# Attention per head in 32-row groups of TensorE over four PSUM banks, P times V at the start of the step

## What was changed

The scores and P times V are computed head by head. Head r of a group of four has rows 32r to 32r+31 as its operands' partitions and a bank of its own (banks 2 to 5), and the four heads of a group follow one another in the instruction stream. k_cur and v_cur no longer hold zeros between heads; a head's 77 keys are padded to 96 (KJ is 3 chunks of 32), and v_cur has one column of ones per head (VW is 33). Per tile the scores become 48 matmuls of 77 columns (12 of 308 before), P times V 144 of 33 columns (36 of 132 before); four mask matmuls of 308 columns stay and now open the banks, ahead of the wait for q. P times V moves to the start of the step, ahead of the q projection. On VectorE the normalisation goes to the start of the step, and other work changes places; a quantisation has one small instruction less (result_scale is left out of scales), and its division has another form. ScalarE copies o_h earlier and takes the exponentials in another order. The down projection goes to bank 6. On the DMA queue the transpose of h_h[1] now comes behind that of the second probabilities, and the load of x_in behind the transpose of o_h; keys are loaded in one transfer, values in 12. TIES_DOWN changes from 1 + 2^-22 to 1 - 2^-22. The core of the diff:

```diff
     GW = GH * KEYS
-    PC = -(-GW // P)
-    VW = P + GH
-
-    V_BLOCKS = [(c, h, max(c * P, h * KEYS), min((c + 1) * P, (h + 1) * KEYS)) for c in range(PC)
-                for h in range(GH) if max(c * P, h * KEYS) < min((c + 1) * P, (h + 1) * KEYS)]
+    KJ = -(-KEYS // DK)
+    KW = KJ * DK
+    VW = DK + 1
+    V_LOADS = 16 * KJ * GH
     TILES = BATCH * SEQ // P
...
         rows_ps = bank[0:2]
-        down_ps = bank[4]
-        score_ps = [psum[:, 2:4, :], psum[:, 5:7, :]]
-        pv_ps = psum[:, 5:7, :].rearrange("p a (b w) -> p (a b) w", b=2)
+        head_ps = bank[2:6]
+        score_ps = psum[:, 2:6, 0:GROUPS * KEYS].rearrange("p r (g k) -> p r g k", g=GROUPS)
+        pv_ps = psum[:, 2:6, 0:GROUPS * VW].rearrange("p r (g w) -> p r g w", g=GROUPS)
+        down_ps = bank[6]
         q_bank = o_bank = bank[7]
+        quarter = [slice(r * DK, (r + 1) * DK) for r in range(GH)]
         wqT = sb("wqT", [P, 2, KC, D], BF16)
...
         wdT = sb("wdT", [P, 2, IC, D], BF16)
-        k_cur = sb("k_cur", [P, 2, GROUPS, GW], BF16)
-        v_cur = sb("v_cur", [P, PC, 2, GROUPS, VW], BF16)
+        k_cur = sb("k_cur", [P, 2, GROUPS, KEYS], BF16)
+        v_cur = sb("v_cur", [P, 2, GROUPS, KJ, VW + 1], BF16)
         ident = sb("ident", [P, P])
...
-        probs = sb("probs", [P, HEADS, KEYS])
-        p_h = sb("p_h", [P, 2, 2, GROUPS // 2, PC * P], BF16)
-        ph_room = sb("ph_room", [P, 2 * (GROUPS * PC + IC) * P], BF16)
-        pT = ph_room[:, 0:2 * GROUPS * PC * P].rearrange("p (a s g c t) -> p a s g c t", a=2, s=2, g=GROUPS // 2, c=PC)
-        hT_room = ph_room[:, 2 * GROUPS * PC * P:]
+        probs = sb("probs", [P, HEADS, KW])
+        p_h = sb("p_h", [P, 2, 2, KJ, GROUPS // 2 * P], BF16)
+        ph_room = sb("ph_room", [P, 2 * (GROUPS * KJ + IC) * P], BF16)
+        pT = ph_room[:, 0:2 * GROUPS * KJ * P].rearrange("p (a s j g t) -> p a s j g t", a=2, s=2, j=KJ, g=GROUPS // 2)
+        hT_room = ph_room[:, 2 * GROUPS * KJ * P:]
         hT = [hT_room[:, 2 * ks.start * P:2 * ks.stop * P].rearrange("p (s k t) -> p s k t", s=2, k=len(ks)) for ks in H_KS]
...
                     return ins
+                if a is not None:
+                    pe.wait_ge(pT0_loaded, 16 * a + 16)
+                    pe.wait_ge(pT1_loaded, 16 * a + 16)
+                    if d is not None:
+                        pe.wait_ge(h_done, d * CHUNKS + 3)
+                    for g in range(GROUPS):
+                        for j in range(KJ):
+                            for s, t in PRODUCTS:
+                                for rows, ps in zip(quarter, head_ps):
+
+                                    ins = pe.matmul(ps[:, g * VW:(g + 1) * VW], pT[rows, g // 2, s, j, g % 2, :],
+                                                    v_cur[rows, t, g, j, 0:VW],
+                                                    start=j == 0 and s == t, stop=j == KJ - 1 and s == LO)
+                                    if g == GROUPS - 1 and j == KJ - 1 and s == LO:
+                                        ins.then_inc(pv_done, 1)
                 if n is not None:
...
                 weave("norm")
-                if a is not None:
-                    pe.wait_ge(pT0_loaded, 16 * a + 16)
-                    pe.wait_ge(pT1_loaded, 16 * a + 16)
-                    for g in range(GROUPS):
-                        for c in range(PC):
-
-                            ins = split_product(pv_ps[:, g, 0:VW], lambda s: pT[:, g // 2, s, g % 2, c, :],
-                                                lambda s: v_cur[:, c, s, g, :], c == 0, c == PC - 1)
-                    ins.then_inc(pv_done, 1)
                 if f is not None:
                     pe.wait_ge(xqT_loaded, 16 * f + 16)
                     at_least(pe, h_done, f * CHUNKS)
                     gate_up_chunk(0)
                 if n is not None:
-                    pe.wait_ge(qT_lo, n + 1)
                     pe.wait_ge(mask_ready, n + 1)
                     if a is not None:
                         pe.wait_ge(o_ready, a + 1)
+                    for ps in head_ps:
+                        pe.matmul(ps[:, 0:GROUPS * KEYS].rearrange("p (g k) -> p g k", g=GROUPS), ident_b[:],
+                                  mask_b[:].unsqueeze(1).to_broadcast([P, GROUPS, KEYS]), start=True, stop=False)
+                    pe.wait_ge(qT_lo, n + 1)
                     for g in range(GROUPS):
-                        ps = score_ps[g // 2][:, g % 2, 0:GW]
-                        split_product(ps, lambda s: qT[:, s, g, :], lambda s: k_cur[:, s, g, :], last=False)
-                        ins = pe.matmul(ps.rearrange("p (h k) -> p h k", h=GH), ident_b[:],
-                                        mask_b[:].unsqueeze(1).to_broadcast([P, GH, KEYS]),
-                                        start=False, stop=True)
-                        if g % 2:
-                            ins.then_inc(s_ps, 1)
+                        for s, t in PRODUCTS:
+                            for rows, ps in zip(quarter, head_ps):
+                                last = g == GROUPS - 1 and s == LO
+                                ins = pe.matmul(ps[:, g * KEYS:(g + 1) * KEYS], qT[rows, s, g, :], k_cur[rows, t, g, :],
+                                                start=False, stop=last)
+                                if last:
+                                    ins.then_inc(s_ps, 1)
                 weave("scores")
...
                     act.activation(silu_g[:, c % 2, :], gate_ps[c][:, 0:CW], ACT.Silu).then_inc(silu_done, 1)
-                def exponentials(pair):
-                    act.wait_ge(s_max, 2 * n + pair + 1)
-                    for h in range(2 * pair * GH, 2 * (pair + 1) * GH):
-                        g, c = divmod(h - 2 * pair * GH, GH)
-                        ins = act.activation(probs[:, h, :], score_ps[pair][:, g, c * KEYS:(c + 1) * KEYS], ACT.Exp,
-                                             bias=neg_max[:, h:h + 1])
-                    ins.then_inc(exp_done, 1)
+                def exponentials(half, groups):
+                    for g in groups:
+                        for r in (2 * half, 2 * half + 1):
+                            h = g * GH + r
+                            ins = act.activation(probs[:, h, 0:KEYS], score_ps[:, r, g, :], ACT.Exp,
+                                                 bias=neg_max[:, h:h + 1])
+                    return ins
                 def probabilities_high(pair):
                     act.wait_ge(exp_done, 2 * n + pair + 1)
                     at_least(act, pT_loaded[pair], 16 * n)
-                    act.copy(p_h[:, pair, HI, :, 0:GW],
-                             probs[:, 2 * pair * GH:2 * (pair + 1) * GH, :].rearrange("p (g h) k -> p g (h k)", h=GH))\
+                    act.copy(p_h[:, pair, HI].rearrange("p j (h k) -> p h j k", k=DK),
+                             probs[:, 2 * pair * GH:2 * (pair + 1) * GH, :].rearrange("p h (j k) -> p h j k", k=DK))\
                        .then_inc(p_hi[pair], 1)
                 if n is not None:
                     act.wait_ge(mask_loaded, 16 * n + 16)
-                    at_least(act, s_ps, 2 * n)
+                    at_least(act, s_ps, GH * n)
                     act.activation(mask_b[:], mask_raw[:], ACT.Identity, bias=MASKED, scale=-MASKED)\
                        .then_inc(mask_ready, 1)
                 weave("norm")
+                if a is not None:
+                    act.wait_ge(o_ready, a + 1)
+                    at_least(act, oT_loaded, 16 * a)
+                    act.copy(o_h[:, HI], o_sb).then_inc(o_hi, 1)
                 if n is not None:
...
                     act.copy(xn_h[:, HI], xn).then_inc(xn_hi, 1)
-                if a is not None:
-                    act.wait_ge(o_ready, a + 1)
-                    at_least(act, oT_loaded, 16 * a)
-                    act.copy(o_h[:, HI], o_sb).then_inc(o_hi, 1)
                 if f is not None:
                     silu_chunk(0)
                 if n is not None:
                     at_least(act, p1_lo, n)
-                    exponentials(0)
+                    act.wait_ge(s_max, 2 * n + 1)
+                    exponentials(0, range(GROUPS))
+                    act.wait_ge(s_max, 2 * n + 2)
+                    exponentials(1, range(2)).then_inc(exp_done, 1)
                     probabilities_high(0)
+                    exponentials(1, range(2, GROUPS)).then_inc(exp_done, 1)
+                weave("scores")
                 if d is not None:
                     act.wait_ge(hB_ready, d + 1)
                     at_least(act, hB_loaded, 16 * d)
                     act.copy(h_h[1][:, HI], hq[:, H_PARTS[1]]).then_inc(hB_hi, 1)
-                if n is not None:
-                    exponentials(1)
-                weave("scores")
                 if a is not None:
...
                 own.after(marks[job.name])
-                step_of(job, dve.tensor_scalar(job.sc[:, 1, 0:job.nb], job.sc[:, 0, 0:job.nb], TIES_DOWN / 6.0,
```

(124 more changed lines are left out.)

7 lines of the change are left out of this document (3 added, 4 removed).

## The program it belongs to

```python
x = x + xattn(layernorm(x), ctx, ctx, mask, Wq, bq, Wk, bk, Wv, bv, Wo, bo)   # 16 heads of 32, 77 keys
x = x + ffn(layernorm(x), w_gate, w_up, w_down)
# xattn: q = split(Q @ Wq.T + bq); scores = q @ k.T / sqrt(32), -1e9 where not mask
#        out = concat(softmax(scores) @ v) @ Wo.T + bo
# ffn:   h = silu(fp4(x) @ fp4(w_gate).T) * (fp4(x) @ fp4(w_up).T); out = fp4(h) @ fp4(w_down).T
# fp4(x): per 16 values, scale = max(max|x| / 6, 1e-12); x / scale rounded to
#         0, .5, 1, 1.5, 2, 3, 4, 6 (ties down), times scale
```

## The kernel as it stood

| what | before |
|---|---|
| time, median of 3 | 2224.2 us (2221.6 to 2224.77) |
| profiled execution, its time and its span | 2219.91 us, 2218.1 us |
| TensorE matmul busy | 2063.4 us (93%), 15744 instructions |
| VectorE busy | 1888.9 us (85%), 3380 instructions |
| ScalarE busy | 1175.3 us (53%), 2617 instructions |
| GpSimd busy | 365.5 us (16%), 523 instructions |
| granted TensorE clock, mean | 0.971 of full speed |
| chain that ended last | VectorE 51%, TensorE 13%, issue 11%, GpSimd 9%, DMA 9%, ScalarE 5% |

### Profiler output for the unedited kernel

How to read it: one execution, slowest core, us unless ns; L and a number is a source line. 1 busy time by engine, 2 the same in 40 slices (tenths; PEclk the granted TensorE clock), 3 DMA queues, 4 the chain that set the end, 5 groups by cost and what they waited for, 6 DMA issues and landing times.

```text
span 2218.1 us, 45247 instructions
## 1 busy us (share of the span) xinstructions
PE 2063.4 (93%) x15744; PEld 1330.7 (60%) x15744; DVE 1888.9 (85%) x3380; ACT 1175.3 (53%) x2617; POOL 365.5 (16%) x523
## 2 busy tenths in 40 slices
PE   6335999999999999999999999999999999999998
PEld 4224566666666666666666666666666666666654
DVE  7777888889888888888888988898888888888875
ACT  5444555555555555555555555555555555555531
POOL 4543111111111111111111111111111111111100
PEclk9677999999999999999999999999999999999999
DMA  5333455554555455545555555545555555455542
GB/s 168 81 85 66 104 110 121 121 114 102 121 126 122 99 116 124 119 105 112 120 125 115 107 121 120 118 98 121 122 119 108 117 120 123 107 110 121 118 89 59
DMA packets 667573, 248.06 MB, mean 112 GB/s; under 512 B 619950, under 2 KB 620462, under 8 KB 667542
## 3 DMA queue, kind: packets, MB, share of 16 engines
q1 hardware_dynamic: 665958, 247.67, 50.7%
q10 hardware_dynamic: 1584, 0.01, 0.0%
HBM read 65.97 MB, written 34.82 MB: 45 GB/s over the span
## 4 chain that ended last, share of the span: by engine, by line
DVE 51%; PE 13%; issue 11%; POOL 9%; DMA 9%; ACT 5%; DVEq 1%; SPq 0%; ACTq 0%; POOLq 0%; another core or an unknown queue 0%
PE psum L543 10%; DMA t_room<-halves 9%; DVE h_room L888 5%; DVE h_sc L868 5%; DVE h_room L894 5%; DVE halves L856 4%; POOL ln_rstd L511 3%; DVE h_room L1042 3%; DVE h_room L898 2%; DVE h_room L902 2%; ACT q_room L825 2%; DVE h_sc L884 2%; POOL h_room L484 2%; ACT h_room L846 2%; DVE q_room L1028 2%
## 5 line engine op out<-in xcount | busy, mean ns | idle before, releaser
L614 PE MATMUL psum<-wguT,t_room 128*128 128x352 bf16 x6144 | 948.0, 313 | 2.3 <-DVE h_room L1042 1.8
L614 PEld LDWEIGHTS psum<-wguT,t_room 128*128 128x128 bf16 x6144 | 598.7, 98 | 329.0 <-DVE h_room L1042 2.1
L543 PE MATMUL psum<-wdT,ph_room 128*128 128x512 bf16 x2112 | 479.1, 380 | 5.5 <-DVE io_room L1074 5.2
L543 PEld LDWEIGHTS psum<-wdT,ph_room 128*128 128x128 bf16 x2112 | 207.1, 98 | 240.2 <-issue 9.0
L509 POOL TENSOR_TENSOR ln_var_eps<-ln_mean_var,eps 128x1 f32<-128x1 f32 x128 | 54.1, 422 | 1681.8 <-DVE ln_mean_var L1013 869.1
L766 ACT ACTIVATE silu_g<-psum 128x352 f32<-128x352 f32 x256 | 118.5, 463 | 323.4 <-PE psum L614 322.5
L772 ACT ACTIVATE probs<-psum,neg_max 128x77 f32<-128x77 f32 x1024 | 233.8, 339 | 20.5 <-DVE neg_max L1047 20.5
L543 PE MATMUL psum<-woT,t_room 128*128 128x512 bf16 x768 | 181.1, 386 | 24.0 <-DMA t_room<-halves 23.9
L543 PEld LDWEIGHTS psum<-t_room,wqT 128*128 128x128 bf16 x3072 | 180.4, 99 | 16.4 <-DVE wguT L856 1.8
L794 ACT ACTIVATE t_room<-psum,bq_col 128x128 bf16<-128x128 f32 x256 | 72.9, 368 | 220.2 <-PE psum L543 220.2
L697 ACT ACTIVATE h_sq<-h_room 128x640 bf16<-128x640 f32 (+3 forms) x158 | 121.2, 767 | 124.7 <-DVE h_room L888 117.1
(11 more groups left out here) (101 smaller groups left out, 2773.1 us busy)
## 6 DMA issues: line engine op xcount, KB each, us to landing
io_room<-in_x_dram SPq DMA_DIRECT2D x128, 256.0 KB, 2.8
x_scratch<-x_new SPq DMA_DIRECT2D x64, 256.0 KB, 2.5
x_cur<-x_scratch SPq DMA_DIRECT2D x64, 256.0 KB, 2.8
out_dram<-io_room SPq DMA_DIRECT2D x64, 256.0 KB, 2.1
t_room<-halves SPq DMA_TRANSPOSE x192, 3.1
raw<-in_L_ffn_w_down_dram SPq DMA_DIRECT2D x4, 704.0 KB, 4.3
raw<-in_L_ffn_w_gate_dram SPq DMA_DIRECT2D x11, 256.0 KB, 2.7
raw<-in_L_ffn_w_up_dram SPq DMA_DIRECT2D x11, 256.0 KB, 2.9
```

Source lines behind the costliest of these rows:

```text
L543: ins = pe.matmul(dst, left(i), right(j), start=first and n == 0, stop=last and n == len(PRODUCTS) - 1)
L614: ins = pe.matmul(ps[:, 0:CW], xqT[:, i, kc, :], wguT[:, which, j, kc, cols], start=(kc == 0 and i == j), stop=(kc == KC - 1 and i == LO))
```

## A guess before measuring

TensorE was taken to bound the kernel. Per step, 1.0 us saved on overlapping pairs and the oT wait gone make 1.3 us, less 0.3 us for q: 1.0 us in 64 steps, 64 us, giving 2160 us (2095 to 2300).

## Measured

New time over old: 0.9846, so faster.

| | before | after |
|---|---|---|
| time, median of 4 | 2223.9 us (2221.6 to 2224.77) | 2189.43 us (2188.46 to 2190.24) |
| ratio to before | | 0.9846, 95% interval 0.9829 to 0.9863 |
| span of the profiled execution | 2218.1 us | 2188.5 us |
| TensorE matmul busy | 2063.4 us (93%) | 1954.9 us (89%) |
| VectorE busy | 1888.9 us (85%) | 1884.1 us (86%) |

What follows compares the result with a forecast made beforehand.

Steps and rivals of the forecast that it cites:

- TensorE bounds the steady step: In a 31.39 us step TensorE waits only once, 0.33 us for oT; VectorE has almost 4 us to spare.
- Overlap of four row groups at 14 ns a pair, 2.7 us for 192: Scores and P times V: pairs in four row groups overlap at a quarter of 56 ns, saving 1.0 us a step.
- The wait for oT: TensorE's 0.33 us wait in each step goes, as P times V comes 2.7 us earlier; total saving becomes 1.3 us.
- 0.3 us given back for q: VectorE reaches the low half of q about when TensorE wants the scores, costing 0.3 us a step.
- that nothing else would enter TensorE's path, 1.0 us in each of 64 steps: After pairs, oT wait and q, 1.0 us a step is left; the other VectorE changes cancel off TensorE's path.
- All 64 steps alike: The saving of 1.0 us was taken for each of 64 steps, 64 us in all.
- The strongest way to a slower kernel: Small pairs do not overlap and start every 28 ns: 1.7 us more a step, 2330 us; slower had chance 0.36.

## Afterwards

### Why the time fell by 34.5 us, where 64 us were forecast

**The main cause.** TensorE bounded the kernel, and the four heads of a group now use four row groups of its array, and four PSUM banks, in turn, so their pairs of weight load and matmul overlap: scores, masks and P times V fell by 1.93 us a step, wait for oT included. With the same matmuls in another order, one row group after another, they took 25 ns each instead of 9.3 ns (P times V) and 31 ns instead of 13 ns (scores), and the kernel took 2430.43 us. That order shares the bank as well as the row group between neighbours, and no run separates the two. About two thirds of what it could bring, 73 of 108 us, was given back. The transpose of the second part of h_h moved behind that of the second probabilities on the DMA queue and behind their low half on VectorE, and the down projection waits 1.00 us for it in every step. With that transpose put back ahead of the probabilities on the queue alone, the kernel took 2130.08 us instead of 2189.43 us; with its low half put back on VectorE as well, 2116.07 us and no wait in an ordinary step, 73 us less.

**TensorE bounds the steady step: right.** It waited 0.33 us in 31.39 us before. Even without any wait in the down projection the step stays at 29.42 us, while VectorE is busy for about 27 us of each (88% of 30.49 us in the changed kernel).

**Overlap of four row groups at 14 ns a pair, 2.7 us for 192: right in kind, too dear.** They take 1.34 and 0.61 us, 1.95 us together, 10 ns a pair. The forecast divided the 56 ns start-to-start time of a 128-column pair by four; pairs of 33 and 77 columns run below that. The saving on pairs was thus 1.7 us, not 1.0 us. The Trainium skill, "TensorE: Matmul & The Clock Gate", section "The mechanism", has weight loads overlap matmuls in flight when their row groups differ. This trace agrees, for row groups with a bank each: 9.3 ns against 25 ns.

**The wait for oT: right.** Its 0.33 us are gone, and 0.16 us of issue stand in that place.

**0.3 us given back for q: wrong.** The forecast gave back 0.3 us because VectorE would write the low half of q about when TensorE wants the scores. It does come late, at 1013.23, 0.4 us after TensorE is done with the first gate and up products, but TensorE has the four mask matmuls to run in that time, and 0.1 us is lost (masks and their gap took 0.63 us against 0.53 us before).

**The step that failed: that nothing else would enter TensorE's path, 1.0 us in each of 64 steps.** The step came out 0.90 us shorter, near the forecast by luck, as two errors cancel: 0.9 us more saved on the way to the output projection, and 1.0 us of a new wait that the forecast did not have. The diff names it. The queue issues in program order, so a transpose placed behind one that waits for later data waits too, and VectorE's low half of h_h[1] had moved behind the opening of the second norm's quantisation, a product for h and the low half of the second probabilities. A check of each transpose's order (last write on VectorE, place on the queue, first use on TensorE) would have warned. Before, the second probabilities were issued at 1035.45; an estimate for a transpose right behind them, 1.7 us later, is 1037.1, which is 3.7 us ahead of the use of h_h[1] at 1040.89, and such a transpose took 3.7 us to land (median). No room was left, and TensorE was to get faster. In the changed kernel it is issued 2.9 us before TensorE is ready for it and takes 3.8 us to land.

**All 64 steps alike: wrong.** The three steps that load the values of a batch are 17.9 us longer together than ordinary ones; before, they were not. Of the 17.9 us, 11.1 us are a longer wait for h_h[1], and 6.8 us the second part of the down projection, in which the granted clock averages 0.57 to 0.70 behind that wait. Values now need 12 loads and 10.21 us on the queue, where 6 took 6.26 us, and the transposes stand behind them. With 24 half-size loads, 12.27 us of issue, the waits grew by another 1.6 to 2.0 us each. The other part is lost room: before, h_h[1] was issued 5.4 us ahead of its use even in such a step. With its transpose first on the queue the three steps were 12.1 us longer than ordinary ones. How the rest divides between the loads and the room no run shows. Together with 1.4 us in other steps and 3.3 us at the start and the end, which no run took apart, this is what separates 0.90 us a step from the time measured.

**The strongest way to a slower kernel: a real mechanism, under a condition that did not hold.** It had pairs start one after another at 25 to 28 ns. That is what the chip does when neighbours share a row group: 3.60 us for 144. The Trainium skill, "TensorE: Matmul & The Clock Gate", section "Wait — 56ns, not 53.3ns?", has a floor of about 25 ns between the starts of matmuls, however narrow. The measured 25 ns agree where neighbours share row group and bank, and the 9.3 ns of the changed kernel show that it does not hold across row groups with a bank each.

### What to carry to other kernels

When a product has only 32 rows to contract, put neighbouring matmuls in different row groups and in different PSUM banks: with the same shapes, the order of the stream decided between 9 and 25 ns a pair here. Whether different row groups with one bank would do was not tried. When TensorE gets faster by that, look at every transfer that feeds it: on a queue that issues in order, a transfer must not stand behind one whose data come later than its own, and a rarely run block of loads is a wait for all that stand behind it, with a lower clock behind the wait in this kernel. Count the issue time of strided small loads on the queue before splitting a load by heads.

### What the runs showed of the hardware that was not expected

- A pair of weight load and matmul, both 32 rows deep, starts every 8 ns with 33 columns and every 9 ns with 77 when row groups and banks alternate, weight loads of 128 columns included. (144 pairs take 1.32 us, of which the last matmul has 0.18 us to itself; 48 take 0.61 us, of which it has 0.19 us.) More than twice the columns cost about 1 ns a pair. Between the 32-row matmuls and 128-row ones no gap above 0.16 us shows.
- With one row group at a time, the granted clock fell from full speed to 0.50 within 3.6 us of 33-column pairs in which TensorE was busy all the time, and it was 0.50 through the q projection; with the groups in turn it was 1.00 in an ordinary step, though that one holds a wait of 1.00 us (mean over the span 0.919 against 0.961). Why is not settled by these runs.
- A wait of 2.90 to 5.74 us for a transpose cost TensorE more than itself: in the 5.68 to 6.86 us behind it the granted clock averaged 0.57 to 0.70, and work of 3.99 us took 1.7 to 2.9 us longer.
- Six, 12 and 24 loads of the same values keep the queue for 6.26, 10.21 and 12.27 us, though the bytes are the same: the issue time goes neither by count nor by bytes alone.
- A division with a scalar factor folded in (scalar_tensor_tensor) took no longer than the plain one: 1179 ns on average against 1227 ns over the same 128 instructions.
